# Splitting four gate weights on GpSimd instead of VectorE, and adding the routed rows in even groups of four

### What is the reference?

```python
x = x + jnp.tanh(g_xattn[0]) * _L0_xattn_ref(_layernorm(x, axis=-1), ctx_768, ...)
# _L0_ffn_ref, on _layernorm(x, axis=-1):
shared = _expert(x, Wg_s, Wu_s, Wd_s)        # silu(x @ Wg.T) * (x @ Wu.T) @ Wd.T
logits = jnp.einsum('bsh,eh->bse', x, Wr) + rb
probs = jax.nn.sigmoid(logits)
scores, idx = jax.lax.top_k(probs, TOP_K)    # TOP_K = 2 of 8
cw = (jax.nn.one_hot(idx, E_ROUTED, dtype=x.dtype) * scores[..., None]).sum(-2)
out = shared
for e in range(E_ROUTED):
    out = out + cw[..., e:e + 1] * _expert(x, Wg[e], Wu[e], Wd[e])
x = x + jnp.tanh(g_ffn[0]) * out
```

### What does the change do?

Who splits four gate weights, and how the additions are spread.

The high parts of gates 0 to 2 move on ScalarE from iteration 2 to iteration 5, where that of gate 3 already was. The remainders of gates 0 to 3, which VectorE worked out in iterations 2 and 6, are worked out by GpSimd as soon as each high part is there. The additions of the routed rows no longer take 2, 4, 4, 3 and 3 tiles in iterations 52 to 56, but 4 tiles in each of iterations 53 to 56.

```diff
--- before.py
+++ after.py
@@ -51,15 +51,14 @@
 EARLY = 11
 FRONT = 9
 SLOTS = TOP * B * N
-COMBINED = (2, 4, 4, 3, 3)
+COMBINED = 4
 NCOL = NBLK + NBLK % 2
 HOT = 8
 AHEAD = 5
 LAST = slice(TT - NT, TT)
 UNDER = E * 2 * F2 - FRONT * D
 AT_LOGITS, AT_RANKS, AT_INVERSE = 1, 3, 7
-AT_GATE, AT_UP = {2: range(0, 3), 5: range(3, 4), 7: range(4, 8)}, {8: range(0, 4), 9: range(4, 8)}
-AT_REST = {2: range(0, 3), 6: range(3, 4), 7: range(4, 8)}
+AT_GATE, AT_UP = {5: range(0, 4), 7: range(4, 8)}, {8: range(0, 4), 9: range(4, 8)}
 AT_HOT = {4: (0, 1), 5: (2, 3)}
 NKB = 3
 NPB = 2
@@ -82,16 +81,8 @@
 
 def combines(i):
 
-    n = i - (EARLY + NBLK + 2)
-    if not 0 <= n < len(COMBINED):
-        return range(0)
-    at = sum(COMBINED[:n])
-    return range(at, at + COMBINED[n])
-
-
-def combined_at(t):
-
-    return next(i for i in range(TT + NBLK + 2) if t in combines(i))
+    at = COMBINED * (i - (EARLY + NBLK + 3))
+    return range(at, at + COMBINED) if 0 <= at < TT else range(0)
 
 
 def ends():
@@ -1134,6 +1125,10 @@
             nc.gpsimd.iota(id_i[:], pattern=[[B * N, 2], [P, TT]], base=1, channel_multiplier=1).then_inc(consts, 1)
             nc.gpsimd.iota(trash_i[:], pattern=[[P, NBLK]], base=SLOTS + 1, channel_multiplier=1).then_inc(consts, 1)
             rstd_on_pool(nc, pool, LAST, mv, veps, rstd, power, ln, 1, sq, 0)
+            for e in AT_GATE[5]:
+                pool.wait_ge(gate_hi_ready, e + 1)
+                nc.gpsimd.tensor_tensor(wgu_lo[:, e, :, 0:F2], wgu[:, e, :, 0:F2], gate_hi[:, e].bitcast(F32),
+                                        ALU.subtract).then_inc(lo_ready, 1)
 
             def gather(r):
                 if r >= NXB:
@@ -1480,7 +1475,7 @@
                 dve.wait_ge(y_full, i + 1)
                 r, t = i - EARLY, tile_of(i)
                 if t is not None:
-                    if t >= EARLY and i + 2 > combined_at(t):
+                    if t >= EARLY and i + 2 > EARLY + NBLK + 3 + t // COMBINED:
                         dve.wait_ge(combined, t + 1)
                     nc.vector.scalar_tensor_tensor(out=x1[:, t, :], in0=y_ps[:, 0:D], scalar=tg[:, 1:2],
                                                    in1=x1[:, t, :], op0=ALU.mult, op1=ALU.add).then_inc(y_out, 1)
@@ -1516,8 +1511,9 @@
                 if i >= 2:
                     take_y(i - 2)
                 combine(i)
-                for e in AT_REST.get(i, ()):
-                    rest_gate(e)
+                if i == 7:
+                    for e in AT_GATE[i]:
+                        rest_gate(e)
                 for e in AT_UP.get(i, ()):
                     rest_up(e)
                 if i == AT_RANKS:
```

### What did one profiled run look like?

How to read it: one execution, slowest core, us unless ns; L and a number is a source line. 1 busy time by engine, 2 the same in 40 slices (tenths; PEclk the granted TensorE clock), 3 DMA queues, 4 the chain that set the end, 5 groups by cost and what they waited for, 6 DMA issues and landing times. The chain is left out here.

```text
span 1067.7 us, 15608 instructions
## 1 busy us (share of the span) xinstructions
PE 1024.8 (96%) x5729; PEld 548.0 (51%) x5729; DVE 678.3 (64%) x923; ACT 604.6 (57%) x1120; POOL 204.1 (19%) x212
## 2 busy tenths in 40 slices
PE   5889999999999999999999999998899999999997
PEld 2443444433544434444533353333565888888874
DVE  3989786896677798578788678521487322233326
ACT  2137777777677777577788667774326222322221
POOL 5017500007200003600000030020002234333310
PEclk9989999999999999999999999999999999999999
DMA  6450230430203313203033020110680011111107
GB/s 168 114 140 27 59 63 1 123 63 1 62 2 62 82 43 62 43 21 62 1 62 62 1 62 1 60 60 1 204 289 25 26 50 56 51 54 50 51 25 241
DMA packets 38282, 70.15 MB, mean 66 GB/s; under 512 B 6849, under 2 KB 23361, under 8 KB 38209
## 3 DMA queue, kind: packets, MB, share of 16 engines
q1 hardware_dynamic: 30832, 56.42, 20.4%
q0 software_dynamic: 3744, 10.23, 3.1%
q10 hardware_dynamic: 3632, 2.51, 0.9%
HBM read 33.70 MB, written 9.31 MB: 40 GB/s over the span
## 5 line engine op out<-in xcount | busy, mean ns | idle before, releaser
L679 ACT ACTIVATE probs<-ring_ps 128x512 f32<-128x512 f32 (+1 forms) x832 | 443.1, 597 | 138.2 <-PE ring_ps L839 133.3
L952 DVE TENSOR_REDUCE mpart<-s_ps 128x2 f32<-128x1024 f32 x384 | 458.0, 1221 | 85.8 <-PE s_ps L826 85.8
L839 PE MATMUL ring_ps<-qst,kst 64*128 64x512 f32 (+1 forms) x832 | 233.3, 465 | 3.9 <-ACT probs L679 3.3
L854 PE MATMUL pv_ps<-probs,vp 128*32 128x512 f32 (+2 forms) x1664 | 222.3, 607 | 0.7 <-ACT probs L679 0.7
L839 PEld LDWEIGHTS ring_ps<-qst,kst 64*128 64x128 f32 (+1 forms) x832 | 100.8, 181 | 218.3 <-ACT probs L679 111.1
L826 PE MATMUL s_ps<-kst,qst 63*128 63x512 f32 (+1 forms) x1024 | 182.4, 400 | 8.4 <-DVE mpart L952 7.0
L826 PEld LDWEIGHTS s_ps<-kst,qst 63*128 63x128 f32 x1024 | 92.2, 186 | 69.5 <-DVE mpart L952 43.6
L1163 ACT ACTIVATE h_sb<-gu_ps 128x512 f32<-128x512 f32 x55 | 32.8, 597 | 150.7 <-PE gu_ps L1288 150.7
L1458 DVE TENSOR_TENSOR h_sb<-h_sb,gu_ps 128x512 f32<-128x512 f32 x55 | 37.8, 687 | 119.3 <-ACT h_sb L1163 119.2
L289 POOL TENSOR_SCALAR veps<-mv 128x4 f32<-128x4 f32 x8 | 1.9, 231 | 535.9 <-DVE mv L921 285.7
L1308 PE MATMUL y_ps<-wd,hT 128*128 x312 | 73.8, 379 | 0.0
(11 more groups left out here) (196 smaller groups left out, 1135.9 us busy)
## 6 DMA issues: line engine op xcount, KB each, us to landing
kst<-parts SPq DMA_DIRECT2D x45, 401.0 KB, 5.5
qst<-parts SPq DMA_DIRECT2D x48, 128.0 KB, 4.5
wgu<-in_WgT SPq DMA_DIRECT2D x16, 256.0 KB, 7.9
wgu<-in_WuT SPq DMA_DIRECT2D x16, 256.0 KB, 7.9
wd<-in_WdT SPq DMA_DIRECT2D x8, 512.0 KB, 9.7
wgu<-picked SPq DMA_DIRECT2D x8, 512.0 KB, 7.3
cold<-in_ctxT SPq DMA_DIRECT2D x3, 800.5 KB, 4.1
cold<-in_ctxT SPq DMA_DIRECT2D x6, 400.2 KB, 6.0
```

What stands on the lines that cost most here:

```text
L679: nc.scalar.activation(probs[0:w, m % NPB, h, :], ring_ps[0:w, bank(("st", idx)), :], ACT.Exp, scale=SCALE).then_inc(exp_done, 1)
L839: nc.tensor.matmul(ring_ps[0:w, bank(("st", idx)), :], kst[u % NKB][rows, h // 2, mt * P:mt * P + w], qst[u % NKB][rows, h // 2, :], start ...
L854: last = nc.tensor.matmul(pv_ps[32 * h:32 * h + c1 - c0, :], values[:, c0:c1], probs[0:w, m % NPB, h, :], start=(mt == 0), stop=(mt == MT ...
L952: nc.vector.tensor_reduce(mpart[:, :, p, t, q], s_ps[:, n % NSP], AX.X, ALU.max).then_inc(s_free, 1)
```

### How fast was the old version?

| | before |
|---|---|
| time, median of 3 runs | 1069.99 us (1069.49 to 1073.05) |
| profiled execution: time, span | 1069.49 us, 1067.7 us |
| busy TensorE, VectorE, ScalarE, GpSimd | 96%, 64%, 57%, 19% of the span |
| ScalarE's high part of gate 3, iteration 5 | starts at 790.12 us, lasts 1.06 us |
| `inverse` ends, by the chain of waits | 800.36 us |
| the chain goes over from TensorE to VectorE for good | 1056.65 us |
| the last addition of the kernel ends | 1065.43 us |

### What happened to the run time?

Change in run time: +1.2%.

The kernel after takes 1081.6 us in the median (1080.73 to 1085.98), the kernel before 1069.74 us on the same chip: a ratio of 1.0117, 95% interval 1.0076 to 1.0158. That is about 12 us slower, where 7.6 us were forecast. The profiled execution took 1079.5 us beside 1069.49 us, so 10.0 us of it can be followed in the two traces.

The account below looks back on a forecast made before the run. It took TensorE to set the pace in iterations 2 to 6, then a VectorE chain up to 826. It summed 6.0 us of delay and 1.6 us at the end to 7.6 us: 1077.6 us, range 1071.3 to 1080.0.

Parts of the forecast that it names:

- The lock between the engines: At the last one-hot matrices, VectorE and GpSimd take turns by whole instructions; bounds 0 and 6 us, upper likeliest.
- GpSimd's price: GpSimd's four remainders from about 791.2: an estimated 2.4 us per 1024-column subtraction, 9.5 us for four.
- The delay and the slack: Last one-hot matrices about 8.4 us late, 2.4 us of it slack before TensorE's last quarter; everything behind 6 us later.
- Taking work off VectorE: Iterations 2 to 6: TensorE sets the pace, so removing VectorE's three remainders (3.49 us) gives back nothing.
- The end: Four VectorE additions that filled a wait in iteration 52 run behind, back to back: the end comes 1.6 us later.
- TensorE's clock: Behind the late matrices everything was only to start 6 us later; the sum held no clock term.

Follow-up runs that it names:

- the split on GpSimd alone: The kernel before with the high parts of gates 0 to 3 made in iteration 5 and their remainders on GpSimd, additions as before: 1080.9 us.
- matrices late by VectorE alone: The kernel before with VectorE working out the third one-hot matrix seven times instead of once, no GpSimd work there: 1081.2 us.

### Why the forecast had the right cause and too small a time

**The main cause.** GpSimd's four subtractions of 128x1024 elements fell on the stretch in which VectorE builds the last one-hot matrices, and the two engines took turns for whole instructions. VectorE operations of 0.48 to 1.22 us lasted 2.39 to 2.63 us, and the last matrix came 7.46 us late. TensorE waited 3.66 us in the middle of its product of these matrices, and the gate and up matmuls behind the product (job 7) started 6.14 us later in the expert stage. With the split on GpSimd alone the kernel took 1080.9 us, and with the same four subtractions moved by one iteration, into VectorE's idle time, 1074.4 us; the kernel before took 1071.5 us over 45 executions. With the matrices held up by nearly as much on VectorE, without any GpSimd work, it took 1081.2 us. On top of the delay came a lower clock of TensorE behind its wait.

**The lock between the engines: right.** The forecast had the two engines take turns and built its likeliest sum on it, though no row of before had shown it. The Trainium skill, "SBUF — State Buffer", "SBUF: two separate sides", states that the shared port pair is an exclusive lock, held for a whole instruction, which a VectorE operation with two SBUF inputs contends for against a GpSimd operation that reads SBUF. The traces agree: 2.60 us for a `hot_blk` of 0.49, while an operation with one input in PSUM kept its 0.67 us beside the same GpSimd work. GpSimd waits as well, 3.33 us for an operation of 2.37.

**GpSimd's price: right.** An estimated 2.4 us; 2.37 us measured in the kernel after, 2.34 where nothing was in its way.

**The delay and the slack: near, and the match of their difference was luck.** Forecast were matrices 8.4 us late and 2.4 us of slack, so that everything behind would start 6.0 us later. The matrices came 7.46 us late. This is the sum of four waits inside VectorE's operations, 2.11, 1.17, 2.15 and 2.02 us (the length of each less its length in the kernel before); the second was short because that `hot_row` came in the middle of a GpSimd operation. Job 7 started 6.14 us later, so 1.3 us of slack were left. But where TensorE's wait was filled with matmuls of no use, so that its clock stayed up, job 7 started only 5.35 us later, which is 2.1 us of slack, near the forecast. The other 0.79 us are the last quarter of the product, the only one that stands behind the last matrix: it took 1.90 us instead of 1.07. So a delay forecast too large and a clock effect that was left out made 6.14 beside 6.0.

**Taking work off VectorE: right.** The removed remainders brought nothing: VectorE waited 1.29 us instead of 0.33 for TensorE in iteration 3, and the first one-hot operation began at 787.32 us in place of 787.53, which is only the 0.21 us by which the stage began earlier. With only ScalarE's copies moved and the remainders left on VectorE, the kernel stayed within 0.3 us of before at equal mean clock (each time corrected by 0.79 us per 0.001 of TensorE's mean granted clock, from a line through all executions).

**The end: right.** 1.6 us were forecast for four additions that had filled a wait; with the additions alone the end grew by 1.58 us, and the time at equal clock by 1.4 us.

**The step that failed: TensorE's clock had no term in the sum.** The forecast let everything behind the late product run as fast as before. But behind its wait TensorE was granted the lower of its two levels (1.2 and 2.4 GHz) for longer. One trace of each kernel shows it:

| kernel | TensorE waits in the product | last quarter of the product, us | gate and up of job 7, us | clock over 16 us from the product's start |
|---|---|---|---|---|
| after | 3.66 us | 1.90 | 6.26 | 0.68 |
| only the split on GpSimd | 3.66 us | 1.89 | 6.36 | 0.68 |
| matrices late by VectorE alone | 3.94 us | 1.90 | 5.72 | 0.68 |
| before | no | 0.96 | 5.38 | 0.89 |
| subtractions one iteration later | no | 0.96 | 5.38 | 0.89 |
| only the additions | no | 0.96 | 3.68 | 1.00 |
| only ScalarE's copies moved | no | 0.96 | 3.68 | 1.00 |
| after, wait filled with 32 matmuls | 1.12 us | 1.07 | 3.68 | 1.00 |

The 0.96 us are a quarter of the product's 3.83. The third row has no GpSimd work there, so it is the wait that brings the lower clock. The Trainium skill, "TensorE: Matmul & The Clock Gate", "Part 1: The HAM clock gate", says that the default state is throttled and activity releases the throttle. The three traces with the wait agree, with a clock of 0.85 during the 3.66 us in the kernel after and 0.59 over the matmuls of job 7. But the kernel before had a low clock there too, 0.67, with TensorE busy throughout.

**What the clock cost.** Between the two profiled executions, 10.0 us apart, it makes 0.79 us in the last quarter, 0.88 in job 7 and 1.57 in the first routed block. The last of these is not shown to come from the wait: the block ran at a low clock (0.64) in a kernel without any wait, and at full clock with the split alone, which waits. Averaged over the traces of the table, job 7 took 1.6 us more with the unfilled wait than without one. So an estimate of the whole loss is 5.35 us of delay, 0.79 and 1.6 us of clock and 1.58 us at the end, 9.3 us; the median of the kernel after is 9.2 us above the 45 executions of before.

The clock of whole executions fits. The three kernels with the unfilled wait had a mean of 0.9853 (28 executions, standard error 0.0007), the four without a wait 0.9895 (75 executions, 0.0005), which is 0.0042 less. The 16 us of the table, at 0.68 instead of 0.945 on average, make an estimated 0.0039 of it when spread over a span of 1075 us. At 0.79 us per 0.001 that would be 3.3 us, which overprices it, as part of the low clock falls on the wait itself. A comparison at equal clock leaves this loss out: there the kernel after is 6.8 us above before, 5.4 by the split alone and 1.4 by the additions alone.

**What stays open.** Filling the wait brought the clock back and made the expert stage of the profiled execution 3.2 us shorter, but the median stayed where it was (1080.9 beside 1080.7 us), so it was not shown to save time. By the same estimate the split alone and the delay on VectorE alone should cost 7.7 us, and their medians are 9.4 and 9.7 us up; the times of one kernel have a standard deviation of up to 3.7 us, so the rest is not told from noise. Why the clock falls behind the product in some executions without any wait is not settled. The 11.9 us between the two medians of the result are four executions on either side, with an interval of 8 to 17 us.

### What carries over to other kernels?

Before moving an elementwise operation to an idle GpSimd, look at what VectorE does beside it: where both read two tensors from SBUF they take turns by whole instructions, and a 2.4 us GpSimd operation turns a 0.5 us one into 2.6 us. The same work placed where VectorE is idle cost nothing that could be measured here, so the place matters, not the engine. A delay that makes TensorE wait must be priced with the clock behind it, and work that fills a wait before the end of a chain is not moved behind it for evenness.

### What did the runs show of the hardware?

- The length of a VectorE or GpSimd row includes its wait for the other engine: `hot_blk` 0.49 us alone, 2.60 us beside GpSimd; GpSimd's subtraction 2.34 us alone, up to 3.33 us.
- Behind a wait of 3.66 to 3.94 us in the product, TensorE's clock over 16 us was 0.68 in three traces of three; with the wait filled by matmuls of no use it was 1.00 in the one trace taken.
- TensorE's slow stretch behind the product was there in the kernel before too, at 0.67 with TensorE busy 5.20 of 5.20 us, and was gone in the trace with only the additions changed (1.00, 3.68 us): without a wait it was there in two traces of four.
- The mean granted clock of an execution on one core ran from 0.979 to 0.996, worth 0.79 us per 0.001, which is more than the effect of the additions; at equal clock two kernels of ten executions each are told apart with a standard error of 0.45 us, where their raw times overlap. It takes out also what a change costs by lowering the clock.
